# Graph layers on one core: the sync engine fetches 13 whole columns per convolution in place of 11, with 16 indices per load

## The diff under test

Thirteen columns per convolution (58, 116, ..., 754) are fetched by the sync engine instead of eleven (68, 136, ..., 748). A unit of the schedule has 16 rows instead of eight, so a column has eight units instead of sixteen, and each loads 16 indices at once.

```diff
 SUMMED = NCH - G8
-FETCH_FIRST, FETCH_STEP = 68, 68
+FETCH_FIRST, FETCH_STEP = 58, 58
 FETCHED = tuple(range(FETCH_FIRST, SUMMED, FETCH_STEP))
-FETCH_EACH = 8
+FETCH_EACH = 16
```

## What the kernel has to compute

```python
def _gcn_conv(x, W, b, src, dst, norm, n_nodes):
    h = x @ W
    msg = h[src] * norm[:, None]
    out = jax.ops.segment_sum(msg, dst, num_segments=n_nodes)
    return out + b
...
for W, b, a, g, beta in layers:            # three: 128->256, 256->256, 256->256
    c = _gcn_conv(h, W, b, src, dst, norm, n_nodes)
    c = c * jax.nn.sigmoid(a)
    c = _layernorm(c, g, beta)
    h = jax.nn.elu(c)
return _gcn_conv(h, W3, b3, src, dst, norm, n_nodes)   # 256->128
```

## Baseline

| what | value |
|---|---|
| median of the timed runs | 8142.01 / 8143.02 / 8146.09 us |
| profiled execution, and its span | 8148.85 us, 8147.0 us |
| busy: PE, DVE, ACT, POOL | 5564.4, 5728.0, 3362.8, 5997.5 us |
| POOL gathers of the convolutions (`table_gcn`): rows, hot_v, pay | 1944, 570, 570 |
| a fetched row's transfer on the sync engine, median | 228 ns, and a move of 29 ns |
| index loads on the sync engine (L2125) | 704, median 791 ns |
| PE waits for fetched columns (fetch_rows, prod), 1560 to 6110 us | 60.4 us in 16, 48.5 us in 10 |

### One profiled run, no edit

The page is one execution under the profiler, slowest core; times in us unless marked ns, Lnnn a source line. Parts: engine busy times, 40 slices in busy tenths (PEclk is TensorE's granted clock), DMA queues, the critical chain, the costliest instruction groups (busy, mean ns, idle before and its releaser), DMA issues. The chain is left out here.

```text
span 8147.0 us, 123284 instructions
## 1 busy us (share of the span) xinstructions
PE 5564.4 (68%) x23182; PEld 3817.3 (47%) x23182; DVE 5728.0 (70%) x15020; ACT 3362.8 (41%) x10639; POOL 5997.5 (74%) x6371
## 2 busy tenths in 40 slices
PE   7779746766666666677667676666665555788885
PEld 4445423333444444444444444344444444577774
DVE  7998768888666666767666676555544444699997
ACT  3334357777455552434334333000001111477775
POOL 5777767777677777777677776777777777777775
PEclk9999988888888888999899998788865656788887
DMA  2112144444222225444444444544433332222221
GB/s 86 59 60 71 60 134 118 122 119 117 73 65 65 64 61 149 121 120 121 119 141 121 120 121 132 125 119 118 118 98 62 62 62 60 53 55 55 55 55 43
DMA packets 642646, 748.95 MB, mean 92 GB/s; under 512 B 263264, under 2 KB 502004, under 8 KB 641748
## 3 DMA queue, kind: packets, MB, share of 16 engines
q0 software_dynamic: 237328, 566.29, 25.9%
q1 hardware_dynamic: 404275, 174.62, 8.7%
q10 hardware_dynamic: 272, 0.14, 0.0%
HBM read 615.75 MB, written 124.77 MB: 91 GB/s over the span
## 5 line engine op out<-in xcount | busy, mean ns | idle before, releaser
L968 DVE TENSOR_TENSOR acc<-acc,ps 128x256 f32 (+3 forms) x4662 | 1744.0, 374 | 1484.4 <-PE ps L2043 1177.6
L1315 POOL DMA_INDIRECT rows<-table_gcn,index_dst x1944 | 1853.3, 953 | 659.8 <-issue 567.8
L2043 PE MATMUL ps<-rows,hot 128*128 128x256 f32 (+2 forms) x5452 | 1475.7, 404 | 1118.7 <-DMA rows<-table_gcn,index_dst 375.7
L2043 PEld LDWEIGHTS ps<-rows,hot 128*128 128x128 f32 x5452 | 1073.0, 242 | 1507.4 <-issue 639.2
L1930 ACT ACTIVATE ut<-u,fld 128x128 f16<-128x128 f16 x1568 | 541.9, 392 | 1513.9 <-DVE u L1978 1500.8
L1315 POOL DMA_INDIRECT rows<-table_gat,index_dst x830 | 784.0, 945 | 267.8 <-issue 243.8
L1315 POOL DMA_INDIRECT rows<-table_mean,index_src x782 | 739.5, 946 | 249.2 <-issue 233.5
L1315 POOL DMA_INDIRECT rows<-table_lin,index_dst x782 | 738.0, 944 | 247.3 <-issue 235.3
L1269 PE MATMUL ps<-prod,hot 128*128 128x257 f32 x1564 | 592.8, 494 | 351.0 <-DVE acc L968 186.7
L2022 PE MATMUL ps<-prod,ut 128*128 128x392 f16 x3136 | 731.9, 361 | 0.2 <-ACT ut L1930 0.2
L1315 POOL DMA_INDIRECT hot_v<-table_gcn,index_dst x570 | 543.6, 954 | 173.7 <-issue 160.9
(11 more groups left out here) (455 smaller groups left out, 10967.3 us busy)
## 6 DMA issues: line engine op xcount, KB each, us to landing
fld<-dst_rows SPq DMA_DIRECT2D x98, 544.0 KB, 4.3
fetch_rows<-table_gcn SPq DMA_DIRECT2D x2304, 1.0 KB
rows<-table_gcn,index_dst POOLq DMA_INDIRECT x1944
prod<-table_gcn SPq DMA_DIRECT2D x1920, 1.0 KB
table_gcn<-acc SPq DMA_DIRECT2D x147, 128.0 KB
fld<-left_rows SPq DMA_DIRECT2D x147, 128.0 KB
pay<-dst_rows SPq DMA_DIRECT2D x832, 1.0 KB
rows<-table_gat,index_dst POOLq DMA_INDIRECT x830
```

What stands on the lines that cost most here:

```text
L968: c.nc.vector.tensor_tensor(to, to, product, ALU.add).then_inc(c.added.sem, 1)
L1315: pool.indirect_dma_start(to(q, j), None, table, bass.IndirectOffsetOnAxis(ap=c.idx[k][:, t:t + 1], axis=0)).then_inc(c.gathered[q % per]. ...
L2043: product_ = pe.matmul(c.ps[:, bank(q, j), 0:used], c.hot[:, r % 2, j, :], of_rows, start=t <= SUMMED, stop=t < SUMMED or t == TC - 1)
```

## Forecast, written ahead of the run

The prediction took GpSimd's gathers to bound the kernel and the sync engine to keep up: 10 us for eight gathers less, from 8143.02 us, gave 8133 us, range 8124 to 8147.

## Measured

New time over old: 1.0126, so slower.

The changed kernel takes 8246.62 us (median of three runs, 8242.52 to 8249.29) against 8143.02 us: ratio 1.0126, 95% interval 1.0103 to 1.0149, about 103 us slower. The profiled span went from 8147.0 to 8240.7 us, 93.7 us.

What follows compares the result with a forecast made beforehand.

Steps and rivals of the forecast that it cites:

- GpSimd set the pace before: Second convolution: GpSimd sets the pace where the change acts, at 1.26 us per gathered column.
- eight gathers less are worth 10 us: Two more columns of each convolution come off GpSimd: 2 x 4 x 1.26 = 10 us, all on the path.
- the price of a row: Sync engine's fetches: half of the batch's share of 0.50 us per row goes, so 33 rows cost about 12.5 us.
- the rest of the work: Sync engine, per bin: loads and stores take 2.6 us of the bin's 18.6 to 18.9 us.
- room that was already in use: Second convolution: the sync engine waited 151.9 us for finished bins, claimed as room for either price of a row.
- the old price: Sync engine: 0.50 us per row in batches of eight, 16.5 us a bin for 33 rows.
- GpSimd does not feel late columns: Second convolution: TensorE waits up to 4.5 us for fetched columns, while GpSimd waits on TensorE 0.3 us at most.
- a late last column would reach the end of the pass: End of a pass: the last fetched column moves from 748 to 754 of 782; no size given.
- The risk that was named: Last convolution: sync engine some 0.5 us per bin behind, passes 8 to 10 us longer, about 8165 us; slower 0.09.

## Looking back

### Why the prediction was wrong

**What cost the time.** The main cause is the sync engine's issue time: with 13 columns it issues 128 single-row transfers per 58 columns, 33 per bin (the 128 nodes whose rows are summed together), and with the rest of its work that nearly fills the time that GpSimd takes for the bin's gathers, and in the last convolution exceeds it (18.8 us against 18.5). So it can't make up the lag with which it starts each pass (each convolution), and TensorE waited at 51 of the 52 fetched columns. With each transfer bringing two neighbouring rows, so that half the transfers do for the same columns, schedule, index loads and bytes, the kernel took 8130.04 us in place of 8246.62. A forecast of 8133 us with the sync engine keeping up was thus the outcome of that experiment and not of the change.

**What was right.** GpSimd set the pace before, at 1.26 us per gather, and eight gathers less are worth 10 us: the kernel with half the transfers is 10 us faster than the one before (2 to 18 us by the interval). Nothing in GpSimd's own work grew; a gather still takes 1.26 us.

**The step that failed: the price of a row.** The forecast took 0.26 us of the 0.50 us per row as the row's own (the 228 ns transfer and a 29 ns move), gave the rest to the batch, and let half of that rest go, which made 33 rows cost 12.5 us. Measured: 0.458 us per row, 15.2 us for the 33.1 rows of a bin (128 / 58 x 15). A single batch shows the split, here one of eight in the kernel before and one of 16 in the changed kernel (sync engine's timelines: start, duration, what):

```profile
3066.46 3.15 SPq L2130 DMA_DIRECT2D fetch_rows<-table_gcn  x8
```

```profile
2575.79 6.48 SPq L2130 DMA_DIRECT2D fetch_rows<-table_gcn  x16
```

Eight rows by themselves span 3.15 us and sixteen 6.48, so 0.39 to 0.41 us belong to the row, in which the trace also has a register operation of 37 ns. The 15.97 us of 32 rows in four batches hold three index loads between them, and the 14.67 us in two batches hold one: a load of eight adds (15.97 - 4 x 3.15) / 3 = 1.1 us, and a load of 16 adds 14.67 - 2 x 6.48 = 1.7 us. Half as many loads, each one and a half times as dear, save 0.04 us per row and not 0.12. By itself the load of 16 takes 1252 ns at the median against 791 for eight. With this price alone the forecast's sum would be 15.2 + 2.6 = 17.8 us per bin, which still fits GpSimd's pace, so a second step failed with it.

**The second step: the rest of the work.** 2.6 us per bin for everything that isn't a fetch was read from a quiet bin. In the changed kernel's last pass 39 bins, between these two loads of a bin's left piece, took 18.77 us each:

```profile
5344.43 0.36 SPq L1026 DMA_DIRECT2D fld<-left_rows  x1
...
6076.49 0.36 SPq L1026 DMA_DIRECT2D fld<-left_rows  x1
```

At the measured price 15.2 us of each are rows, so the rest is 3.6 us on average; the sync engine waited for 5.6 us in all of them together. The rest is taken to be further index loads and changes of fetch buffers, which a quiet bin has not; it was not split further. 15.2 + 3.6 = 18.8 us is more than GpSimd's 18.5 us (about 15 columns per bin, 14.7 of them gathered, at 1.26 us). The forecast's sum had 12.5 + 2.6 = 15.1. In the three passes before, the same 39 bins took 18.7 to 18.8 us each and held 17 to 21 us of waits for finished bins and 4 to 5 us for free fetch buffers, so the sync engine's own work there is some 18.1 us, 0.4 us under GpSimd's 18.5. There it doesn't exceed GpSimd's pace; it only has too little room to catch up, and which wait holds it up in which bin was not settled.

**The third: room that was already in use.** The 151.9 us of waits for finished bins in the second convolution were taken as room for either price. By the forecast's own figures the old price left none: 16.5 + 2.6 = 19.1 us per bin against 18.6 to 18.9. And only 75.2 of the 151.9 us lay in the 39 bins from the tenth left load to the last, 1.9 us per bin; 51.3 us lay behind the last left load, too late to fetch for that convolution. Nor does the sync engine start a pass level: it copies the left pieces first. In the last convolution its first left load came 72.1 us after the first gather (at 5035.68 us) before, and 89.6 us after it (at 5083.14 us) now:

```profile
5107.74 12.56 SPq L1026 DMA_DIRECT2D fld<-left_rows  x1
```

```profile
5172.74 13.51 SPq L1026 DMA_DIRECT2D fld<-left_rows  x1
```

In the second convolution it was 70.0 us and is 86.6. Before, the sync engine made up for the start of the last pass with bins of 18.0 us, (5965.95 - 5265.04) / 39; now, at 18.8, it can't.

**Where the lag comes out.** GpSimd gathers up to 32 columns ahead, so TensorE can fall behind by some 40 us before GpSimd notices. The forecast saw TensorE wait up to 4.5 us for fetched columns (4.8 with the second buffer) and GpSimd no more than 0.3 us for TensorE, and took it that GpSimd does not feel late columns. It did say that a late last column would reach the end of the pass, but gave this no price in its sum. The lag was only put off: when GpSimd is done with a pass, TensorE has the columns of the ring still ahead of it, and the gap before the next pass grows from 19 to 42 us. Of the 97 us that the four passes lost and gained, 77 are in these gaps and 32 in stops of the last pass, where the ring ran full; 10 came back from the gathers, which leaves 2 us open.

**The risk that was named.** The forecast did name the case in which the sync engine falls behind, at about 8165 us. It was too low, since it counted only the last pass's deficit and a lengthening of 8 to 10 us in each pass; they lengthened by 8, 20, 20 and 49. With 13 columns and the old batches of eight, the price from which that risk was worked out, the kernel took 8382.06 us.

**What was not the cause.** With 12 columns, the last of them at 756, the kernel took 8142.4 us, the time of before, with gaps of 17 to 19 us: the nearness of the last column to the end of the pass costs nothing by itself. With 11 columns and 16 indices per load it took 8138.98 us against 8140.18: the larger units cost nothing either. Nor was it TensorE's clock: averaged over the span, the granted clock was 0.848 of full speed before and 0.837 in the changed kernel, and at 0.841 the kernel with half the transfers lost nothing.

### What to carry to other kernels

When work moves from the engine that sets the pace to one with idle time, take the helper's whole cost per turn from long stretches of the trace (here 39 bins, not one), at the price that was measured for the whole sequence and not for its longest instruction; a helper that starts each pass behind needs clear room below the pace to make up for it. A deep ring hides a late helper from the engine ahead of it until the pass ends, so look at the gap between passes and not only at the waits inside. The Trainium skill, "DMA: Bandwidth & Descriptors", section "Rules for kernel authors", advises to coalesce many small transfers into a large one; the runs agree, as the same bytes in half the transfers turned 103 us of loss into 10 us of gain. That kernel brought neighbouring rows and not all the needed ones, so it shows the price of a transfer and is no way to fetch these columns.

### What was not expected of the hardware

A column of 128 rows of 1 KB costs GpSimd 1.26 us as one indirect gather, and the sync engine 128 x 0.458 = 59 us as single-row transfers: moving one gather away buys 1.26 us for some 47 times as much issue time elsewhere. The load of 16 indices is 1252 ns at the median but up to 3617 ns in the changed kernel; the load of eight is 791 ns, and at most 1228 ns in the kernel before; what makes the long ones was not tried.
